# First projection weights in the room of the bulk pieces, and the last layer's matrix built in the last attention unit

## The chip, the cores and the metric

One core of a Trainium2 chip runs the whole program in one launch. The metric is the device time of an execution in microseconds (us); lower is better.

## The reference, cut to what matters

Four layers on x of 64 x 32 x 512, each added to x. The first three (per-sequence mixing, LoRA, grouped GELU heads, gated LoRA) matter here only as the "early layers". Then comes attention with a paged cache, and a linear layer with LoRA:

```python
q = rmsnorm(x @ Wq.T) ; k = rmsnorm(x @ Wk.T) ; v = x @ Wv.T      # 32 query, 8 key heads of 128
q, k = rope(q, pos), rope(k, pos)                                   # pos = length + 0..31
o = softmax(mask(q @ [k_cache[pages], k].T / sqrt(128))) @ [v_cache[pages], v]
y = o @ Wo.T
M = W.T + sum_n (2 * lora_weights[n]) * lora_A[n].T @ lora_B[n].T   # what the last layer amounts to
out = x3 + bias + y @ M
```

Products of float32 values are made from two float16 halves each: high and low part, three matmuls (`mm3`).

## The kernel before, in words

**Engines and order.** Each engine has its own in-order list of instructions, written out by hand, and semaphores join them. The program is a row of blocks; at the end of a block all engines meet, and SP waits there for its transfers. The parts are `early_weights`, `early_layers`, `attention` and `last_ffn`.

**Early layers.** The 2048 rows are worked in NG = 4 groups of 512. Beside the layers, ACT and DVE split the caches and the attention weights into float16 halves: 18 pieces of 128 x 1024 per group, first 8 of the caches, then 10 of the weights. SP loads a piece to one of three slots of `bg_raw` (L398), ACT writes its high half and DVE its low half to `bg_split`, and SP stores both to DRAM (L412 for the cache, L415 for `w3_split`). SP runs one loop over the groups: store piece i, load piece i + 3; after piece 11 the next group's x rows; at the end of a group the rows of x3 (L433), once DVE has added the last term (`x_up`). In the last group the last three loads fetch padding, and the x rows of group 0 are read again. The first head pair's ten weight pieces are written in group 0.

**Attention.** NR = 64 units: 4 head pairs (`HP`) by 16 tiles of 4 sequences (`NT`). A unit has J = 8 steps, one for a sequence and a key head. In step j of a unit, PE runs `weigh` (probabilities by V, of the step before), `score` two steps ahead, `turn_probs`, `turn_keys` three steps ahead, in steps 4 to 7 `write_out` of the former unit, and one `slot` of the preparation of the next unit's Q, K and V. The slots are: 0 project K and V, 1 and 2 project Q halves, 3 turn K, 4 and 5 turn the Q halves, 6 products of new keys and queries. Between them DVE does `rope` (which waits for POOL's `tables`), POOL `rotate` (L1021 to L1028), ACT the squares, and ACT and DVE split the turned results in high and low halves (KN, QT). The last unit has no slots. POOL gathers cache pages by an indirect DMA (L1002), four per unit. `scores` (L1194, L1195), `exps`, `sums`, `prob_hi`, `prob_lo` make the probabilities on DVE and ACT, `kt_evac` and `pt_evac` (L1147, L1148) bring turned keys and probabilities to SBUF.

Ahead of the first unit everything is serial: SP issues two constants (L933) and ten weight pieces (L919: K and V, then Q, then WO) to the tile W3; POOL clears VN, waits for the constants, prepares `nw` (L1035, L1038), makes the tables (L1010), issues two gathers, then rotates; DVE makes masks and clears Y (L1310), then does its slots; PE does all seven slots, then turns two keys and makes two scores.

**Last layer.** `last_ffn` loads the small factors, W and the bias (L1500), builds M in two halves `MT` (ABH conversions L1543, L1545 and L1582, four products into four PSUM banks, L1585 adds W into `MF`, L1548 and L1588 split it), and works 16 tiles: `y_hi` (L1538), `y_lo` (L1570), turn (L1619), evacuation (L1554), product, addition of XB (x3 plus bias, POOL L1525) into RS (L1595), store. PE waits for all of MT after the first turn.

## Time and profile before

| | us |
|---|---|
| median of 3 runs | 2928.68 (2925.49 to 2929.84) |
| profiled execution | 2934.7 |
| its span, first to last instruction | 2932.9 |
| PE busy | 2704.8 (92%) |
| DVE, ACT busy | 2088.1, 2092.2 (71% each) |
| POOL busy | 1182.1 (40%) |
| mean granted TensorE clock | 0.975 of full |

The early layers end and attention begins at about 532 us of the span, attention ends at about 2856 us. Idle time of an engine costs something only where the chain that ends last passes through it. The page gives busy shares of the whole span; what happens at the two borders must be read in timelines. A timeline row has start, duration, engine, line, operation, and in brackets the idle time before it with what released it. SPq is SP's queue of DMA issues.

### The profile page before, as it was taken

To read this page: it belongs to the slowest core of one execution; us is meant where nothing else is said; L and a number is where in the kernel's file an instruction comes from. 1 tells how busy PE (TensorE), PEld (TensorE's weight loads), DVE (VectorE), ACT (ScalarE), POOL (GpSimd) and SP (SyncE) were. 2 spreads that over 40 slices of the span, in tenths; PEclk is the share of its full clock that TensorE was granted. 3 is DMA by queue.
4 is the path that set the end of the run, shared out by engine and by line. 5 is a ranking of instruction groups with operands and counts; after the bars stand their busy time and mean duration, and the time that the engine had idled before them with its cause. 6 is when DMAs were issued, how large, how long until landed. Compare 5 with 4: busy or idle time off the path is not lost. (4 is left out here: it accounts for less than half of the span.)

```text
span 2932.9 us, 86191 instructions
## 1 busy us (share of the span) xinstructions
PE 2704.8 (92%) x27500; PEld 1813.8 (62%) x27500; DVE 2088.1 (71%) x5509; ACT 2092.2 (71%) x5577; POOL 1182.1 (40%) x1737
## 2 busy tenths in 40 slices
PE   1889779699999999999999999999999999999987
PEld 1454444366666666666666666666666666666663
DVE  5667767577777777777777777777777777777763
ACT  4545645377777777777777777777777777777762
POOL 4010110354445444444544444444544544444422
PEclk7899999799999999999999999999999999999998
DMA  5646546533333343433333434333334433333324
GB/s 182 194 142 227 179 164 201 205 128 124 118 124 127 118 161 124 155 118 118 120 125 111 170 131 137 118 118 119 127 122 161 155 124 118 118 120 126 122 81 133
DMA packets 116658, 408.20 MB, mean 139 GB/s; under 512 B 16338, under 2 KB 41234, under 8 KB 83090
## 3 DMA queue, kind: packets, MB, share of 16 engines
q0 software_dynamic: 38720, 273.17, 27.4%
q1 hardware_dynamic: 77906, 134.63, 13.9%
q8 instruction: 16, 0.26, 0.0%
q14 instruction: 16, 0.13, 0.0%
HBM read 352.17 MB, written 47.19 MB: 136 GB/s over the span
## 5 line engine op out<-in xcount | busy, mean ns | idle before, releaser
L1194 DVE COPY SS<-SN 128x32 f32<-128x32 f32 x512 | 176.3, 344 | 404.1 <-PE bank L100 383.6
L1207 DVE SCALAR_TENSOR_TENSOR PH<-SS,st,PH 128x544 f16<-128x544 f32 x512 | 461.1, 901 | 2.0 <-ACT PH L1141 1.2
L1141 ACT ACTIVATE PH<-SS,st 128x544 f16<-128x544 f32 x512 | 382.5, 747 | 107.7 <-DVE st L1203 101.1
L98 PE MATMUL bank<-PT,KV 128*128 128x128 f16 x2048 | 370.8, 220 | 34.3 <-ACT PT L1148 34.3
L1099 ACT ACTIVATE SS<-SS,st 128x544 f32<-128x544 f32 x512 | 389.5, 761 | 0.1
L1195 DVE CUSTOM_DVE_ANT_0 SS<-bank,MK,mnew 128x512 f32<-128x512 f32 x512 | 381.0, 744 | 0.0
L1354 PEld LDWEIGHTS bank<-ident,PH 128*128 128x128 f16 x4096 | 290.7, 98 | 130.9 <-issue 18.8
L100 PE MATMUL bank<-PT,KV 128*128 128x128 f16 x2048 | 369.7, 219 | 0.0
L99 PE MATMUL bank<-PT,KV 128*128 128x128 f16 x2048 | 369.7, 219 | 0.0
L1147 ACT ACTIVATE PT<-bank 128x512 f32<-128x512 f32 x512 | 303.1, 592 | 74.0 <-PE bank L1355 73.8
L1354 PE MATMUL bank<-ident,PH 128*128 128x128 f16 x4096 | 341.1, 219 | 1.5 <-DVE PH L1207 1.5
L1113 ACT ACTIVATE junk<-bank 128x128 f32<-128x128 f32 x640 | 177.7, 278 | 229.5 <-PE bank L100 215.3
L1002 POOL DMA_INDIRECT KV<-kv_split,ic x256 | 283.3, 1106 | 118.9 <-issue 106.7
L1333 PE MATMUL bank<-ident,KV 128*128 128x128 f16 x4096 | 314.0, 220 | 0.7 <-ACT KT L1095 0.7
L1095 ACT ACTIVATE KT<-bank 128x512 f32<-128x512 f32 x512 | 309.7, 605 | 6.5 <-PE bank L1333 6.4
L98 PE MATMUL bank<-W,x3T 128*128 128x512 f16 x768 | 292.8, 381 | 9.4 <-DMA W<-w_split 9.3
L99 PE MATMUL bank<-W,x3T 128*128 128x512 f16 x768 | 292.6, 381 | 0.0
L100 PE MATMUL bank<-W,x3T 128*128 128x512 f16 x768 | 292.6, 381 | 0.0
L1001 POOL TENSOR_TENSOR mark<-power 128x1 f32<-128x1 f32 x256 | 49.2, 192 | 543.0 <-PE bank L100 532.7
L98 PEld LDWEIGHTS bank<-PT,KV 128*128 128x128 f16 x2048 | 200.1, 98 | 100.7 <-ACT PT L1148 67.4
L1333 PEld LDWEIGHTS bank<-ident,KV 128*128 128x128 f16 x4096 | 251.6, 98 | 1.5 <-ACT KT L1095 1.0
L1021 POOL TENSOR_TENSOR TK<-TK,T 128x256 f32<-128x256 f32 x64 | 46.5, 726 | 463.4 <-DVE T L1235 463.4
(278 smaller groups left out, 7561.6 us busy)
## 6 DMA issues: line engine op xcount, KB each, us to landing
bg_raw<-in_bulk SPq DMA_DIRECT2D x75, 512.0 KB, 4.5
w_split<-bg_split SPq DMA_DIRECT2D x80, 256.0 KB
W<-w_split SPq DMA_DIRECT2D x40, 512.0 KB, 6.0
kv_split<-bg_split SPq DMA_DIRECT2D x128, 128.0 KB
VN<-VH SPq DMA_DIRECT2D x256, 32.0 KB, 1.8
YT<-in_x SPq DMA_DIRECT2D x5, 1024.0 KB, 6.3
x_rows<-X SPq DMA_DIRECT2D x4, 1024.0 KB, 4.3
KV<-kv_split,ic POOLq DMA_INDIRECT x256, 5.8
```

The lines of the kernel that those rows point to most:

```text
L98: pe.matmul(psum, left(0), right(0), start=first, stop=False, skip_group_check=True)
L99: pe.matmul(psum, left(0), right(1), start=False, stop=False, skip_group_check=True)
L100: return pe.matmul(psum, left(1), right(0), start=False, stop=last, skip_group_check=True)
L1002: pool.indirect_dma_start(KV[:, b, :, :].rearrange("p c n -> p (c n)"), None, kv_rows, bass.IndirectOffsetOnAxis(ic[:, b:b + 1], 0)).then_ ...
L1095: act.activation(KT[:, j % 2, :, :].rearrange("p h k -> p (h k)").bitcast(F32), KTB[:, :], ACT.Copy).then_inc(s["kt_ev"], 1)
L1099: act.activation(SS[:, j % 2, :], SS[:, j % 2, :], ACT.Exp, bias=st[:, j % 2, 0:1], scale=-1.0, accum_out=st[:, j % 2, 2:3]).then_inc(s["e ...
L1141: act.activation(PH[:, j % 2, 0, :], SS[:, j % 2, :], ACT.Copy, scale=st[:, j % 2, 4:5]).then_inc(s["ph_hi"], 1)
L1147: act.activation(PT[:, j % 2, :, 0:CL].bitcast(F32), PTB[:, :].rearrange("p (h k) -> p h k", h=2), ACT.Copy).then_inc(s["pt_ev"], 1)
L1195: dve.tensor_tensor_reduce(SS[:, j % 2, 0:CL], SB[j % 2][:, :], MK[:, j // 2, :], 1.0, mnew[:, j:j + 1], ALU.add, ALU.min, st[:, j % 2, 0: ...
L1207: dve.scalar_tensor_tensor(PH[:, j % 2, 1, :], SS[:, j % 2, :], st[:, j % 2, 4:5], PH[:, j % 2, 0, :], ALU.mult, ALU.subtract).then_inc(s[ ...
L1333: last = pe.transpose(halves[2][:, (h * CC + c) * P:(h * CC + c + 1) * P], KV[:, b, c, k0:k0 + HD], res["ident"][:, :])
L1354: pe.transpose(halves[3][:, (h * CC + c) * P:(h * CC + c + 1) * P], PH[:, j % 2, h, c * P:(c + 1) * P], res["ident"][:, :])
```

## The change

1. One tile `wqkv` of six places (2 x 1024 float16 halves each) now lives through the whole program. The raw buffer of `early_weights` and the tiles `bg_raw` (places 0 to 2) and `bg_split` (places 3 to 5) of the early layers lie in it. Attention reads K/V weights from places 0 and 1 and Q weights from places 2 to 5; WO has a tile of its own.
2. SP's last early group is written out. It drops the re-read of x rows and the three padding loads; instead the first head pair's K/V and Q pieces are loaded: places 0 to 2 after the stores of pieces 15, 16 and 17, then, after the stores have landed, places 3 to 5, and then the rows of x3.
3. In attention's start SP loads only constants and WO. POOL issues indices and two gathers ahead of its wait for the constants. Y is cleared in three parts (a quarter, a quarter, a half) after DVE's slots 0, 2 and 3. PE turns the first two keys before slots 4 and 5, and ACT evacuates them likewise.
4. M is built in the last unit: SP loads lw, A, B and W after the last VN copy; ABH is made in steps 2 and 3; PE makes one product at the end of each of steps 4 to 7 in one bank (PB[0]); DVE adds W in place; the halves of MT follow from steps 5 and 6 on and end beside the last `write_out`. AB, ABH, W and MT lie in `wqkv`. `last_ffn` loads only the bias and the x3 rows, and PE no longer waits for MT.

```diff
+                for slot in range(RB):
+                    sp.wait_ge(split_out[slot], 32 * QP * (GP // RB + 1))
+                for i in range(GP):
+                    store_piece(NG - 1, i)
+                    if i + RB < GP:
+                        load_piece(sp, NG - 1, i + RB, i % RB)
+                    else:
+                        first_weights(i % RB)
                 for slot in range(RB):
                     sp.wait_ge(split_out[slot], 32 * QP * (NG * GP // RB + 1))
-                    sp.wait_ge(bulk_in[slot], 16 * (NG * GP // RB + 1))
+                    first_weights(RB + slot)
+                rows_out(NG - 1)
...
                 for dst, src in consts:
                     sp.dma_start(dst[...], src).then_inc(s["const_in"], 16)
-                load_w(0, WKV_RANGE, "wkv_in")
-                load_w(0, WQ_RANGE, "wq_in")
                 load_w(0, WO_RANGE, "wo_in")
...
+                sp.wait_ge(s["kv_mm"], NR)
+                sp.wait_ge(s["q_mm"], 2 * NR)
+                for dst, src in factors:
+                    sp.dma_start(dst[...], src).then_inc(s["f_in"], 16)
...
                 pool.memset(VN[:, :, :, :], 0.0).then_inc(s["vn_zero"], 1)
+                pool.wait_ge(s["marked"], 1)
+                indices(0)
+                gather(0, 0, True)
+                gather(0, 1, True)
                 pool.wait_ge(s["const_in"], 16 * len(consts))
...
+                    if last and j == 2:                                   # ACT
+                        act.wait_ge(s["f_in"], 16 * len(factors))
+                        act.activation(ABH[:, 0, 0, :], AB[:, 0, :], ACT.Copy).then_inc(s["ab_hi"], 1)
+                    if last and j == 3:
+                        act.wait_ge(s["b_ok"], 1)
+                        act.activation(ABH[:, 1, 0, :], AB[:, 1, :], ACT.Copy).then_inc(s["ab_hi"], 1)
+                    if last and j >= 5:
+                        matrix_hi(j - 5)
...
+                    if last and j == 2:                                   # DVE
+                        dve.wait_ge(s["f_in"], 16 * len(factors))
+                        dve.tensor_scalar(lw2[:, :], lw[:, :], 2.0, None, ALU.mult).then_inc(s["w2x"], 1)
+                        dve.wait_ge(s["w2x"], 1)
+                        dve.tensor_scalar(AB[:, 1, :], AB[:, 1, :], lw2[:, 0:1], None, ALU.mult).then_inc(s["b_ok"], 1)
+                    if last and j == 3:
+                        for i in range(2):
+                            dve.wait_ge(s["ab_hi"], i + 1)
+                            dve.tensor_tensor(ABH[:, i, 1, :], AB[:, i, :], ABH[:, i, 0, :], ALU.subtract).then_inc(s["ab_lo"], 1)
+                    if last and j >= 4:
+                        dve.wait_ge(s["m_mm"], j - 3)
+                        dve.tensor_tensor(WT[:, j - 4, :], PB[0][:, :], WT[:, j - 4, :], ALU.add).then_inc(s["mf"], 1)
+                        if j >= 6:
+                            matrix_lo(j - 6)
...
-                dve.memset(Y[:, :, :], 0.0).then_inc(s["y_add"], 1)
-                dve.wait_ge(s["y_add"], 1)
                 for j in range(7):
                     slot(None, j, 0)
+                    if j in (0, 2, 3):
+                        part = slice({0: 0, 2: NT // 4, 3: NT // 2}[j], {0: NT // 4, 2: NT // 2, 3: NT}[j])
+                        ins = dve.memset(Y[:, part, :], 0.0)
+                ins.then_inc(s["y_add"], 1)
...
+                    if last and j >= 4:                                   # PE
+                        c = j - 4
+                        pe.wait_ge(s["ab_lo"], 2)
+                        if c:
+                            pe.wait_ge(s["mf"], c)
+                        else:
+                            pe.wait_ge(s["sn_ev"], NR)
+                        mm3(pe, PB[0][:, :], lambda h: ABH[:, 0, h, c * P:(c + 1) * P], lambda h: ABH[:, 1, h, :],
+                            True, True).then_inc(s["m_mm"], 1)
-                for j in range(7):
+                for j in range(4):
                     slot(None, j, 0)
-                for m in range(2):
-                    turn_keys(m, 0, m)
+                turn_keys(0, 0, 0)
+                slot(None, 4, 0)
+                turn_keys(1, 0, 1)
+                for j in (5, 6):
+                    slot(None, j, 0)
...
-                for dst, src in ins:                                      # last_ffn
-                    sp.dma_start(dst[...], src).then_inc(s["f_in"], 16)
+                sp.dma_start(bias[:, :], a["bf_rep"]).then_inc(s["bias_in"], 16)
...
-                pe.wait_ge(s["mt_lo"], KC)
```

## Rows read from the trace of the kernel before

**Rows 1.** Head of the page: the span.
```profile
span 2932.9 us, 86191 instructions
```
**Rows 2.** Chain of waits that ended last: start, us, what.
```profile
2858.36 8.55 DMA bias<-in_bf_rep
...
2929.75 0.69 DVE RS L1595
```
**Rows 3.** Timeline of PE, 2835 to 2885: start, us, instruction, idle before.
```profile
2855.14 0.38 PE L100 MATMUL bank<-W,OT 128*128 128x512 f16 x1
2871.22 0.61 PE L98 MATMUL bank<-ABH 128*128 128x512 f16 x1 [15.70 <-DVE ABH L1582]
...
2880.17 0.38 PE L98 MATMUL bank<-MT,YT 128*128 128x512 f16 x1
```
**Rows 4.** Timelines of ACT and DVE in the last block.
```profile
2856.55 1.15 ACT L1538 ACTIVATE YH<-Y 128x512 f16<-128x512 f32 x2 [6.77 <-PEq L914]
2877.82 0.58 ACT L1554 ACTIVATE YT<-bank 128x512 f32<-128x512 f32 x1
...
2857.22 1.29 DVE L1570 TENSOR_TENSOR YH<-Y,YH 128x512 f16<-128x512 f32 x2 [0.97 <-ACT YH L1538]
```
**Rows 5.** Windows of the last block; after the engines: PEclk, DMA share, GB/s.
```profile
2860.00:2861.00 1.00, 0.00 (x0) 0.00 (x0) 0.00 (x0) 0.00 (x0) 0.00 (x0) 0.53 0.64 227
...
2880.00:2882.00 2.00, 2.00 (x12) 0.89 (x10) 0.26 (x1) 1.12 (x2) 0.00 (x0) 0.64 0.00 0
...
2884.00:2930.00 46.00, 45.71 (x295) 23.97 (x293) 18.41 (x29) 14.60 (x26) 18.15 (x14) 1.00 0.53 165
```
**Rows 6.** SP's DMA issues at the first seam; time to landing of L919.
```profile
524.30 0.36 SPq L398 DMA_DIRECT2D bg_raw<-in_bulk  x1
528.10 0.39 SPq L433 DMA_DIRECT2D x_rows<-X  x1
532.86 0.36 SPq L933 DMA_DIRECT2D iota<-in_c_iota  x1
...
DMA to landing us min/median/max: 3.7/13.5/15.8
```
**Rows 7.** Windows of the first seam, same columns as rows 5.
```profile
524.00:527.00 3.00, 2.57 (x12) 1.09 (x12) 1.64 (x3) 1.29 (x3) 0.00 (x0) 1.00 0.76 244
527.00:529.00 2.00, 0.61 (x9) 0.42 (x8) 2.00 (x4) 1.57 (x3) 0.00 (x0) 1.00 0.07 27
529.00:532.00 3.00, 2.01 (x28) 1.38 (x25) 2.64 (x6) 2.05 (x2) 0.00 (x0) 1.00 0.94 350
```
**Rows 8.** Timeline of PE at attention's start.
```profile
540.34 0.61 PE L98 MATMUL bank<-W,x3T 128*128 128x512 f16 x1 [9.33 <-DMA W<-w_split]
...
564.74 0.63 PE L98 MATMUL bank<-KT,QT 128*128 128x512 f16 x1
```
**Rows 9.** Timeline of POOL at attention's start.
```profile
536.22 0.89 POOL L1035 TENSOR_SCALAR nw<-nw 128x64 f32<-128x64 f32 x2 [1.51 <-DMA nw<-in_norm_w]
...
539.28 0.87 POOL L1010 TENSOR_TENSOR tab<-sin,nw 128x128 f32<-128x128 f32 x2
...
542.15 0.97 POOL L1002 DMA_INDIRECT KV<-kv_split,ic  x1 [0.16 <-issue]
...
557.92 1.04 POOL L1028 TENSOR_TENSOR TQ<-TQ,rstd 128x512 f32<-128x512 f32 x1
```
**Rows 10.** Timeline of DVE at attention's start.
```profile
539.28 6.88 DVE L1310 MEMSET Y<- 128x8192 f32 x1 [1.65 <-issue]
...
547.17 0.41 DVE L1233 TENSOR_TENSOR TK<-bank,tab 128x256 f32<-128x256 f32 x1
...
556.67 0.69 DVE L1255 TENSOR_TENSOR QT<-bank,QT 128x512 f16<-128x512 f32 x1 [2.25 <-ACT QT L1134]
```
**Rows 11.** Last unit: PE timeline, POOL timeline; then WT's time to landing.
```profile
2835.19 0.23 PE L98 MATMUL bank<-PT,KV 128*128 128x128 f16 x1 [0.41 <-ACT PT L1148]
...
2824.34 0.95 POOL L1002 DMA_INDIRECT KV<-kv_split,ic  x1 [0.15 <-issue]
...
DMA to landing us min/median/max: 6.2/6.2/6.2
```

More of the change, by code:

```diff
@@ L910, in attention @@
         OB = [banks[4], banks[5]]
+        AB, ABH, WT, MT, lw, lw2 = (last_layer[n] for n in ("AB", "ABH", "WT", "MT", "lw", "lw2"))
+        factors = [(lw, a["lw_rep"]), (AB[:, 0, :], a["Af"]), (AB[:, 1, :], a["Bf"]),
+                   (WT.rearrange("p c n -> p (c n)"), a["Wf"])]
         kv_rows = dram["kv"].rearrange("(r c) n -> r (c n)", c=CC)
@@ L1040, in _ @@
                 tables(0)
-                pool.wait_ge(s["marked"], 1)
-                indices(0)
-                gather(0, 0, True)
-                gather(0, 1, True)
                 for i in range(3):
@@ L1462, in _, with last_ffn @@
                 write_out(NR - 1, range(QH))
-def last_ffn(nc, a, dram, res, banks, halves, Y, out):
-    ER = E * R
+def last_ffn(nc, a, dram, res, banks, halves, Y, MT, out):
     with ExitStack() as ctx:
@@ L1607, in _ @@
             def _(pe):
-                pe.wait_ge(s["ab_lo"], 2)
-                for c in range(KC):
-                    mm3(pe, banks[4 + c][:, :], lambda h: ABH[:, 0, h, c * P:(c + 1) * P], lambda h: ABH[:, 1, h, :],
-                        True, True).then_inc(s["m_mm"], 1)
                 def turn(n, i, first):
```

130 lines of the change are left out of this document (70 added, 60 removed).

## The prediction, on record before the run

> **What bounds the kernel now.** I read the span and the chain of waits first, then the PE timeline and the stage windows at the two seams of the program (early layers to attention, attention to last layer), then the queues at those seams. The span is 2932.9 us [rows 1], the profiled execution's own time 2934.7 us, so 1.8 us lie around the span; the median of the runs shown is 2928.68 us, 6.0 us under the profiled one. I work every term in trace time and subtract the sum from the median. PE is 92% busy, and from the second attention unit to the last unit but one the diff changes no instruction's order, so only the seams can move.
>
> At the last seam PE ends the output product with a matmul of 0.38 us started at 2855.14, then waits 15.70 us for ABH, until 2871.22, and starts the first tile's product at 2880.17 [rows 3]. The chain says why: the bias transfer, last of five input loads, lands at 2866.91, and only then is the matrix built [rows 2]. Y's own halves are ready far earlier: ACT finishes both by 2857.70, DVE both by 2858.51 [rows 4]. From 2884 to 2930 PE is busy 45.71 of 46 us at full clock [rows 5]: the rest of the last layer is PE's pace, 3.03 us a tile (twelve matmuls 0.215 apart and eight transposes, 15 tiles in the 45.5 us to the RS row of [rows 2]).
>
> At the first seam the last group's rows leave SP's queue at 528.10 and the next block starts at 532.86 [rows 6]. PE then waits 9.33 us for W and starts at 540.34; its first score starts at 564.74 [rows 8].
>
> **The last block, minus 20.9 us.** What goes: four loads ahead of bias, two ABH conversions and two subtractions, four products, four additions, eight conversions and subtractions of MT. None is on the path any more. What is late next is turn, evacuation and product of tile 0. YH's first half-pair is complete at about 2857.9 (2857.22 plus half of 1.29) [rows 4]; turn 0 runs 2857.95 to 2858.5, turn 1 to 2859.1, the YT evacuation takes 0.58 [rows 4], so the product starts at 2859.3 instead of 2880.17: 20.9 us earlier. The other cover is XB: bias and two X tiles are now the first three issues. With up to 4.5 us per landing and 1.3 to 1.5 us for POOL's addition, XB of tile 0 is there at 2862 to 2863, when product 0 ends (4.3 us from the start in rows 3 at half clock would be 2863.6). If it came 2 us later, product 2, which needs RS 0, would just begin to wait, so I cost it at nothing, at most 1 us.
>
> The clock decides another 1.7 us. It fell 4.7 us after the last matmul (0.53 in the window 2860 to 2861, so at about 2860.06) and it fell again around 2880.6 (0.64 over 2880 to 2882), where PE had only had sixteen transposes since the four products [rows 5]; product 0 then cost 4.3 us against 2.6 at full clock. After the change PE again has only two turns between 2855.5 and 2859.3, so I take product 0 at half clock as before: difference nothing, bounds minus 1.7 (clock stays) and plus 1.3 (all of product 0 and a turn at half clock). The Trainium skill, "TensorE: Matmul & The Clock Gate", section "HAM oscillation — how this bites in real kernels", says that a wait between bursts puts the array back to half rate and the next burst starts cold. By that rule product 0 is slow and the term stays 20.9; without it the term would be 22.6.
>
> **The last attention unit, plus 4.3 us.** This is what the end pays. (a) The factor loads are queued on SP behind the last VN copy, which leaves about when POOL issues the last gather, 2824.34 [rows 11]. Three short issues of 0.35 to 0.43 us come first, so WT goes out near 2825.9 and lands 6.2 us later if alone [rows 11], at 2832.1. It is not alone: 1 MB of gather lies beside 1.5 MB of factors, 2.5 MB at the 350 GB/s of [rows 7] is 7.1 us, so 2832.4, and at 244 GB/s 2835.5. ACT and DVE meet this wait at the end of step 2, when ACT has just released PE's weighing of step 3, at 2832.1 (one step of 3.07 us before 2835.19 [rows 11]) plus a KT evacuation: 2832.6. Stall 0 to 3 us; I take 0.8. Behind the wait stand ACT's next exponential and DVE's sums, which step 3 needs. The gather's own reader comes at 2834.2, two us past its present landing, and slips at most a us. (b) In steps 0 to 3 PE waits for PT once a step, 0.41 us [rows 11]: ACT sets the pace. ACT's two ABH conversions (0.63 us, 0.5 net of overlap) cost 1.0; DVE's scaling and subtractions fit into its 0.7 us wait for each exponential. (c) In steps 4 to 7 PE writes out the former unit too and is nearly full. Each step gets three more matmuls at 0.215: 0.65 x 4 = 2.6, less waits of some 0.2 in two steps: 2.2. DVE, waiting for each product at a step's tail, adds W in 0.69 and prepares probabilities for the step after next, so that its chain (addition 0.7, sums 0.35, ACT 0.75, its own 0.78, the mask and scores 1.0) has some 1.3 us in hand. (d) After the last weighing DVE has W's last addition and one subtraction ahead of the OT half that PE waits for: 0.3. Sum 0.8 + 1.0 + 2.2 + 0.3 = 4.3; bounds 2.0 (only PE's own products, ACT and DVE hidden) and 7.
>
> **The first seam, minus 4.3 us.** Two things move against each other.
>
> The block starts later. SP now issues, from 524.3, four 512 KB weight loads ahead of the row store where one padding load stood. 1.57 MB more at 350 GB/s for a share of 0.94 [rows 7] is 4.2 us; the engines stood idle for 1.9 us before the store, from 527.1 on (one 512 KB load was through by then), which leaves 2.3 us. The row store lands at 534.5 instead of 532.2, and SP and with it the block start at 535.2. That a transfer is late by what is queued ahead of it is in the trace: ten W loads, issued within 7.5 us, landed 3.7 to 15.8 us after issue [rows 6]. "DMA: Bandwidth & Descriptors" of the Trainium skill, section "Queues, rings and completion order", has each DMA engine take its descriptors in ring order, which speaks against this change; by it the store waits for all four loads, by free overtaking the block would start at 532.9 and the term be minus 6.6. Bounds for the start: 533.4 (only the piece issued last is in the way) and 538 (loads at 244 GB/s).
>
> PE then has its weights and starts at 535.3, not 540.34; even at half clock (5.2 us) K and V are projected at 540.5 and squared at 541.3. The rope of K waits for the tables. POOL waited 1.51 us for nw at 536.22, had tables at 540.15, and spent 3.0 us on indices and two gathers, 540.15 to 543.12 [rows 9]. Now the gathers go first and fill that wait: tables at block start + 8.8 (7.3 + 3.0 - 1.5), so 544.0, where K's rope began at 547.17 [rows 10]. That is 3.2 us earlier, not 5: the tables are the new bound. Rope, rotation and second projection follow at their old distances, with a quarter of Y's zeroing (6.88 us whole [rows 10], so 1.7) fitting before Q's squares; the last rotation, which began its final product at 557.92 and ended at 558.96 [rows 9], ends at 555.6. But DVE has the half of Y's zeroing, 3.4 us, ahead of the first QT half: free at about 556.5, against 556.67 before [rows 10]. PE turns the second Q half at 557.3, 1.7 us earlier than before (559.0), the KN products follow at 559.8. The two key turns that stood between them and the first score (561.55 to 564.74, with ACT's evacuations) are already done under the Q rotations: the gathers they need were issued at 538.9. So the score starts at 560.5 against 564.74 [rows 8]: 4.2 to 4.3 us. WO's loads, VN's copies and Y's zeroing lie beside this.
>
> Nothing else is charged: the last group's missing re-read of X and two padding loads fell where no engine waited for them, and the three seams between head pairs show no wait for W.
>
> **Sum.** -20.9 + 4.3 - 4.3 = -20.9 us. 2928.68 - 20.9 = 2907.8 (profiled: 2934.7 becomes about 2913.8). About 0.2%, 6 us, is what this measurement tells from no change.
>
> **Rivals.**
> Warm and uncrowded: the clock holds at the last seam (-1.7) and the store is hardly delayed (-2): 2904.1. For it: PE has two turns in the gap; against: rows 5 show the fall after just that.
> The seam gives nothing: the store lands 4 us later still, or half the zeroing and the tables take turns holding DVE; first-seam term 0: 2912.1. For it: W loads landing after 15.8 us [rows 6]; against: they had 5 MB to move.
> The last unit becomes a chain: if each of steps 4 to 7 runs PE 3.8, DVE's addition and sums 1.0, ACT 0.75, DVE 0.78 one after another, 6.3 us instead of 3.4, that costs 11.7 rather than 2.2: 2917.3. For it: DVE blocks in order on PE's product; against: a step's slack of 1.3 us.
> Slower: the clock stays at half through the last block, since PE enters it without the 16 us of products that come before now. A tile at half clock costs 6.06 us, 3.03 more; from the seventh such tile on the whole gain is gone, with all fifteen left the time is 2907.8 + 45.5 = 2953.3. Against: 2884 to 2930 holds 1.00 once PE is full, a state it reaches after one product.
> The change doing nothing would need the matrix still to be waited for; nothing in the block names it any more.
>
> **Chances.** Forecast (2905.5 to 2911) 0.53, warm 0.20, seam gives nothing 0.16, chain 0.08, slower 0.02, nothing 0.01. Faster 0.97, within 0.2% 0.01, slower 0.02. The range 2902 to 2915 leaves out the chain's upper part and the clock case, and below it both bounds at once.
>
> **What would show it.** PE's idle before tile 0's turn near 2.5 us, not 15.7, and product 0 about 2.7 us after the block's start; granted clock in that product. A wait of ACT or DVE for WT in step 2. Steps 4 to 7 longer by 0.5 to 0.65 each. The row store landing near 534.5, POOL's tables 8.8 us after the block's start as K rope's releaser, QT held by a zeroing, the first score 25.3 us after the block's start (31.9 now). I am wrong if steps in the middle change, if the matrix's steps cost over 7 us, or if the block starts past 538.

## The result, and the profile after

The changed kernel takes 2896.78 us (median of 4 runs, 2893.71 to 2898.69) where the kernel before takes 2928.75 on the same chip: ratio 0.9887, 95% interval 0.9872 to 0.9902. Repeated in a later measurement it was 2895.51 against 2925.35, ratio 0.9901 (0.9887 to 0.9915). The forecast was 2907.8 with a range of 2902 to 2915, so the kernel is faster as said, by 32 us instead of 21, and the time lies under the range. The profiled execution took 2893.7 us, its span is 2891.9.

Page of the changed kernel, the span and the chain that ended last:

```profile
span 2891.9 us, 86041 instructions
...
## 4 chain that ended last, share of the span: by engine, by line
PE 2%; DVE 0%; ACT 0%; issue 0%
PE bank L109 0%; PE bank L111 0%; PE bank L110 0%; PE bank L1680 0%; DVE YH L1651 0%; DVE RS L1661 0%; ACT YH L1627 0%; ACT YT L1635 0%
```

The bias transfer is gone from the chain [rows 2]: the last block is now turns, products and evacuations from its start on.

I cut both traces at three marks that each kernel has: the start of the attention's block (SP's first issue in it), the first copy SS<-SN of DVE, and the first low half of the last unit's probabilities (DVE's eighth PH<-SS,st,PH from the end). The table is worked out from starts in the trace, in us; it holds the later runs too.

```
                   early   block to    first copy to   from there
                   part    first copy  last unit       to the end
before             532.9   33.5        2254.8          111.8
before, again      534.8   34.8        2248.9          109.6
after              535.5   27.5        2234.4           94.6
after, again       537.5   27.5        2234.4           94.8
pad64_before       533.3   33.1        2246.8          109.1
first_only         532.7   29.5        2233.7          107.1
last_only          537.8   32.2        2243.9           96.2
p_pool             535.7   26.0        2246.2           92.9
p_loads            534.0   40.4        2234.6           94.4
p_order            538.5   30.0        2233.7           94.7
pool_alone         533.4   40.7        2234.5          107.3
delay_pad64        533.7   37.3        2239.4          109.8
min_before         531.1   33.9        2261.5          111.6
fin_again          536.2   29.1        2234.3           93.3
best_again         532.8   28.1        2233.6           93.3
```

Two stretches did what the forecast said of them. The end (last unit and last block) gained 17.2 us by the first pair of profiles and 14.8 by the second, where 16.6 was said; the first seam gained 3.4 and 4.6, where 4.3 was said. The early part moves by some 6 us from one trace to the next, with the old first seam (531.1 to 537.8) as with the new one (532.7 to 538.5), so a difference of 2 or 3 us there between two single traces proves little. The third column is the surprise: 14.5 to 20.3 us went in some 60 attention units whose instructions stand in the same order in both kernels.

**The middle.** The time from one Y<-bank addition of DVE to the next is one unit. In the kernel before, units take 35.37, 35.60 or 35.83 us (11, 12 and 36 of 59; 4, 46 and 9 in its second profile); after, all 59 take 35.37, in both profiles. PE's work is the same. One row of the groups of instructions differs, DVE's copy of the new keys' scores, first as it is before, then after (busy us and mean ns behind the bar):

```profile
L1194 DVE COPY SS<-SN 128x32 f32<-128x32 f32 x512 | 176.3, 344 | 404.1 <-PE bank L100 383.6 <-DVE mnew L1263 18.5
```

```profile
L1259 DVE COPY SS<-SN 128x32 f32<-128x32 f32 x512 | 125.6, 245 | 387.0 <-PE bank L111 366.3 <-DVE mnew L1328 18.2 <-issue 0.3
```

A copy of 128x32 does not need 344 ns. Timeline of DVE and POOL in a unit of 35.60 us of the kernel before:

```profile
702.95 1.07 DVE L1194 COPY SS<-SN 128x32 f32<-128x32 f32 x1
703.94 0.74 DVE L1195 CUSTOM_DVE_ANT_0 SS<-bank,MK,mnew 128x512 f32<-128x512 f32 x1
...
704.81 1.01 DVE L1207 SCALAR_TENSOR_TENSOR PH<-SS,st,PH 128x544 f16<-128x544 f32 x1
...
702.94 1.04 POOL L1028 TENSOR_TENSOR TQ<-TQ,rstd 128x512 f32<-128x512 f32 x1
```

and at the same place of a unit after:

```profile
697.95 0.18 DVE L1259 COPY SS<-SN 128x32 f32<-128x32 f32 x1
698.04 0.75 DVE L1260 CUSTOM_DVE_ANT_0 SS<-bank,MK,mnew 128x512 f32<-128x512 f32 x1
...
698.92 0.78 DVE L1272 SCALAR_TENSOR_TENSOR PH<-SS,st,PH 128x544 f16<-128x544 f32 x1
...
697.95 1.08 POOL L1077 TENSOR_TENSOR TQ<-TQ,rstd 128x512 f32<-128x512 f32 x1
```

The reader is to see that both engines start within 10 ns of each other. If POOL is first, DVE's 0.18 us copy ends only with POOL's instruction, 1.07 us; if the copy is first, POOL's instruction takes 1.08 instead of 1.04. The probabilities behind it (PH) start 1.86 us behind the copy in the one case and 0.97 in the other, and 0.23 us of that reaches the unit's end. That one of DVE and POOL holds the other back for a whole instruction is in the Trainium skill, "SBUF — State Buffer", section "SBUF: two separate sides", as an exclusive port pair: the first to start has it, the other waits for the whole instruction. The rows agree where POOL is first, 1.07 us of copy beside 1.04 us of POOL; where the copy of 0.18 us is first, POOL's row is only 0.04 us longer. And by the recorded starts the copy is sometimes first though it starts some ns behind POOL, as the end of this section shows.

There is a first tie of the kind, at 11.48 us of a unit, with POOL's multiplication of TK. Timeline of DVE and POOL there in the kernel before, in a unit of 35.60 us and then in one of 35.83:

```profile
690.05 0.64 DVE L1194 COPY SS<-SN 128x32 f32<-128x32 f32 x1 [1.76 <-PE bank L100]
...
690.04 0.61 POOL L1028 TENSOR_TENSOR TK<-TK,rstd 128x256 f32<-128x256 f32 x1
...
796.64 0.18 DVE L1194 COPY SS<-SN 128x32 f32<-128x32 f32 x1 [1.76 <-PE bank L100]
...
796.64 0.66 POOL L1028 TENSOR_TENSOR TK<-TK,rstd 128x256 f32<-128x256 f32 x1
```

Here the fast copy makes the slow unit: POOL's gather behind it then takes 1.18 us instead of 1.57, POOL comes 0.35 us earlier to its next rotation, and two later copies fall into POOL's instructions (1.53 and 0.49 us). So three lengths of a unit come from two ties of a few ns: 35.37 with the copy waiting at the first tie and first at the second, 35.60 with it waiting at both, 35.83 with it first at the first. In the eleven traces that have POOL's new order of the first seam no unit is of the last kind; of the eight with the old order six have some. Starts within the unit in ns, means over some 60 units, for eleven of the nineteen traces:

```
                POOL starts   copy starts   copy minus   units of
second tie      (mean)        (mean)        POOL, ns     35.37 / 35.60 / 35.83
before          24371.3       24377.7        3 to 10     11 / 12 / 36
before, again   24366.6       24377.3        5 to 17      4 / 46 /  9
pad64_before    24365.4       24377.4       -2 to 17      2 / 57 /  0
last_only       24365.2       24377.2        5 to 17      4 / 54 /  1
p_pool          24366.1       24377.4       -1 to 15      3 / 55 /  1
delay_pad64     24370.1       24372.6       -2 to 8      39 / 20 /  0
after           24384.2       24377.3      -15 to 1      59 /  0 /  0
after, again    24382.1       24377.0      -13 to 2      59 /  0 /  0
first_only      24377.3       24373.0      -12 to 5      59 /  0 /  0
p_loads         24380.3       24377.5      -12 to 8      58 /  1 /  0
pool_alone      24379.1       24376.5       -8 to 7      58 /  1 /  0
```

In all nineteen, at either tie, the copy goes first where it starts up to some 6 ns behind POOL and waits where it starts later (the largest lead that still went first was 7, the smallest that waited 4).

### The profile page after: what moved, and what is told of

It reads as the page before. It is cut to its first block and busy times, and to the rows that moved or that the text cites. A ratio compares the mean times of both kernels' runs of the same rounds, so it can differ in the third digit from the quotient of the medians.

```text
span 2891.9 us, 86041 instructions
## 1 busy us (share of the span) xinstructions
PE 2685.2 (93%) x27500; PEld 1813.2 (63%) x27500; DVE 2042.1 (71%) x5511; ACT 2095.6 (72%) x5577; POOL 1239.6 (43%) x1737
## 5 line engine op out<-in xcount | busy, mean ns | idle before, releaser
L1259 DVE COPY SS<-SN 128x32 f32<-128x32 f32 x512 | 125.6, 245 | 387.0 <-PE bank L111 366.3
L1051 POOL DMA_INDIRECT KV<-kv_split,ic x256 | 298.1, 1164 | 107.0 <-issue 77.2
L109 PE MATMUL bank<-wqkv,x3T 128*128 128x512 f16 x768 | 292.7, 381 | 6.5 <-PEq L407 5.1
L110 PE MATMUL bank<-wqkv,x3T 128*128 128x512 f16 x768 | 292.4, 381 | 0.0
L111 PE MATMUL bank<-wqkv,x3T 128*128 128x512 f16 x768 | 292.3, 381 | 0.0
```

The source lines that it names most:

```text
L109: pe.matmul(psum, left(0), right(0), start=first, stop=False, skip_group_check=True)
L110: pe.matmul(psum, left(0), right(1), start=False, stop=False, skip_group_check=True)
L111: return pe.matmul(psum, left(1), right(0), start=False, stop=last, skip_group_check=True)
L1051: pool.indirect_dma_start(KV[:, b, :, :].rearrange("p c n -> p (c n)"), None, kv_rows, bass.IndirectOffsetOnAxis(ic[:, b:b + 1], 0)).then_ ...
```

## The experiments

**Where the tiles stand.** The first theory: the change allots two 32-byte tiles ahead of the attention's, so that these stand 64 bytes higher. One run gives the kernel before that shift, the other takes it from the changed kernel.

```
+        ctx.enter_context(nc.sbuf_tensor("pad", [P, 16], F32))
         attention(nc, a, dram, res, banks, halves, Y)
```

> The kernel before, with one unused tile of 64 bytes a partition ahead of the attention's tiles, so that these stand 64 bytes higher, as they do in the changed kernel; no instruction differs. Layout theory (the 20.3 us that the middle units lost come from where the tiles stand, which shortens POOL's power on 128x2 from about 0.725 to 0.721 us and so lets POOL's rotation start ahead of DVE's third copy in every unit): all units take 35.37 us where they now take 35.37, 35.60 or 35.83, the copies' sum falls from 176 to about 126 us, and the time is 2928.7 - 20 = about 2909 (2905 to 2915). Rival A (the other order of work at the seams, or the phase in which the first unit starts, does it): units as before, 2928.7 within 3. Rival B (program code and semaphore numbers): units as before, 2928.7 within 3.

> The changed kernel with its two small tiles lw and lw2 (32 bytes a partition each) allocated behind the attention's tiles instead of ahead of them, so that these stand at the addresses of the kernel before; the same instructions in the same order. Layout theory: the units mix again (35.37, 35.60, 35.83), the copies' sum is near 176 us, and the time is 2896.8 + 11 to 20 = 2908 to 2917. Rivals A and B (order at the seams, phase, program code): units 35.37 throughout and 2896.8 within 3.

Measured: 2923.84 beside 2925.54 (ratio 0.9996, 0.9986 to 1.0006) and 2896.39 (0.9904, 0.9888 to 0.9921). In the first, 57 of 59 units take 35.60, in the second 58 take 35.37. The theory falls: the addresses don't decide.

**One seam each.** first_only builds the matrix behind the attention as before; last_only has the old first seam.

```
first_only:                                   last_only:
 last_ffn(): as before, with its five loads    SP: ten W loads in the attention's block
-last unit: f_in, ABH, m_mm, mf, MT            POOL, DVE, ACT, PE: old order of the first seam
```

> The changed kernel with the last layer's matrix built behind the attention as before; the early loads of the first weights and the order of the first seam stay, and so do the tiles' addresses. What the last part of the change gave is then missing: by the two traces the last block took 76.4 us before and 53.8 after (-22.6), and the stretch from the last unit's first product to the block 33.6 before and 38.9 after (+5.3), so 2896.8 + 17.3 = about 2914 (2911 to 2917). The last block should fall back to half clock for its first products. Layout theory: units of 35.37 throughout. Rival (the middle's gain belongs to the last unit's new work, by way of program code): units mix, some 20 us more, about 2934.

> The changed kernel with the first seam as before: the first projection weights load in the attention, and SP's, POOL's, DVE's and PE's order there is the old one; the matrix in the last unit stays, and so do the tiles' addresses. Theory: the first seam gave 3.4 us at the first score (and 0.5 at the last early product counted otherwise), so 2896.8 + 3.4 = 2900.2 (2898 to 2903), units of 35.37 throughout. Rival A (the seam's new order sets the phase from which all units run at 35.37): the units mix again and the time is some 20 us more, about 2920. Rival B (the first seam gives nothing that lasts): 2896.8.

Measured: 2908.52 (0.9949, 0.9931 to 0.9966) and 2908.67 (0.9939, 0.9923 to 0.9956). first_only has 59 units of 35.37; last_only has 54 of 35.60. So the middle's gain belongs to the first seam's edits. Both times missed what was expected: last_only lies between its theory (2900.2) and its rival A (about 2920), with the units of the rival. The end of first_only costs 12.6 us more than that of the changed kernel, where 17.3 was expected; the clock does fall back, as its windows show (PEclk is third from the end), and PE waits for the matrix:

```profile
2838.00:2842.00 4.00, 0.00 (x0) 0.00 (x0) 1.08 (x3) 1.15 (x2) 0.41 (x1) 0.50 0.52 201
2842.00:2850.00 8.00, 4.79 (x20) 2.01 (x20) 5.60 (x8) 2.92 (x6) 3.04 (x2) 0.67 0.01 3
```

```profile
2843.98 0.61 PE L109 MATMUL bank<-ABH 128*128 128x512 f16 x1 [13.69 <-DVE ABH L1646]
```

That wait is 15.70 us in [rows 3] and 13.69 here and in the second profile of the kernel before: the old end varies from run to run, by the landing of its loads.

**Another form of the copy.** The values stay the same.

```
-dve.tensor_copy(SS[:, j % 2, CL:CL + S], SN[:, j, :])
+dve.tensor_tensor(SS[:, j % 2, CL:CL + S], SN[:, j, :], SN[:, j, :], ALU.min)
```

> The kernel before with DVE's copy SS<-SN written as a TENSOR_TENSOR, the minimum of SN with itself: the same values by another form of instruction. Theory of the port: a COPY of f32 waits for a POOL operation under way (0.18 us free, 0.64 to 1.54 with one), and this TENSOR_TENSOR doesn't, as DVE's other TENSOR_TENSORs of the units overlap POOL's freely. All 512 then take 0.15 to 0.3 us, neither tie is there, no unit takes longer than 35.37, and as the two copies that still wait in a unit of 35.37 don't any more, perhaps less: 2928.7 - 20 = 2909 or below (2895 to 2912). Rival (the wait isn't of the form; every DVE instruction waits in that place): the sum of this line stays near 176 us and the time within 3 of 2928.7. Rival 2 (the wait passes on to the next DVE instruction, CUSTOM_DVE_ANT_0 behind it): this line falls, that one rises by as much, and the time stays.

Measured: 2940.49, slower (1.0049, 1.0035 to 1.0063). Groups of DVE:

```profile
L1194 DVE TENSOR_TENSOR SS<-SN 128x32 f32<-128x32 f32 x512 | 199.3, 389 | 411.8 <-PE bank L100 390.9 <-DVE mnew L1263 18.6
```

The theory that the wait is of the copy's form alone falls: with both inputs in SBUF a TENSOR_TENSOR waits just so, 1.55 and 0.50 us in the two places of a unit where the copy took 1.53 and 0.49, and 0.19 where it is free. (The same section of "SBUF — State Buffer" in the Trainium skill counts such an instruction in, against a POOL instruction that reads SBUF, and the durations agree.) But the run shows the price of the first tie. The new form moved POOL's multiplication of TK from 11.470 to 11.487 in the unit, DVE came first in all 59 units, and all of them took 35.84 or 35.85: the slow kind throughout, 12.6 us more in the middle than the second profile of the kernel before.

**POOL moved by itself.** First a clear of 128x1 between the power and the multiplication, which changed nothing.

> The kernel before with the unused 64 bytes (units of 35.60 us in its profile), and one more instruction: in a unit's third rotation POOL clears one column (128x1) between the power and the multiplication by it. Theory of the second tie: units of 35.60 are those in which POOL's multiplication TQ<-TQ,rstd starts some 8 ns ahead of DVE's copy SS<-SN (offsets 24.369 and 24.378 in the unit), so that the copy takes 1.06 us; where POOL starts 1 ns behind it (24.381 and 24.380) the copy takes 0.18 and the unit 35.37. POOL's extra instruction of about 0.1 us then makes the kernel faster: the copy at 24.38 takes 0.18, units 35.37 (up to 35.45), and the time is 2923.8 - 60 x 0.23 = about 2910 (2907 to 2915). Rival (the order of the two is a sign and not the cause, the units' length comes from elsewhere): units stay 35.60, 2923.8 within 3. Rival 2 (POOL is what bounds the unit there, and 0.1 us more on it is 0.1 us more in each unit): 2930.

Measured: 2924.35 (0.9994, 0.9979 to 1.0008), POOL's second-tie start at a mean of 24.369. Its units are 13 of 35.37, 35 of 35.60 and 11 of 35.83. The clear took 0.09 us inside a gap of 0.14 and did not move POOL, so this tested nothing. Then an instruction that fills the gap:

```
                     pool.tensor_tensor(rstd..., ALU.pow)
+                    if i == 2:
+                        pool.tensor_scalar(nudge[:, :], ssq[:, h0:h0 + nh], ...)
                     pool.wait_ge(s["turned"], n * 3 + i + 1)
```

> The kernel before with the unused 64 bytes, and in each unit's third rotation one more TENSOR_SCALAR of POOL (128x4, 0.19 us) between the power and the multiplication by it. The clear of 128x1 tried before took 0.09 us and lay whole in the 0.14 us that POOL stands between the two, so the multiplication still started at offset 24.368 and nothing was tested; this one is longer than that gap and should put it at 24.42 to 24.46. Theory of the second tie (over ten traces DVE's copy waits where it starts more than 6 ns behind POOL's multiplication, and goes first, in 0.18 us, where it starts up to 6 ns behind it or ahead): the copy at 24.375 goes first in all units, these take 35.37 to 35.42 where they took 35.60, and the time is 2924 - 11 to 14 = 2910 to 2913, though POOL does 12 us more work. Rival (the order is a sign only): 2924 within 3. Rival 2 (POOL's 0.05 us of delay is paid by the path in each unit): 2927.

Measured: 2914.24 (0.9963, 0.9949 to 0.9977). Its rows, groups of POOL and of DVE:

```profile
L1028 POOL TENSOR_SCALAR nudge<-ssq 128x4 f32<-128x4 f32 x64 | 12.3, 192 | 0.0
```

```profile
L1198 DVE COPY SS<-SN 128x32 f32<-128x32 f32 x512 | 144.1, 282 | 391.1 <-PE bank L100 370.1 <-DVE mnew L1267 18.5
```

POOL does 12.3 us more work and the median is 10 us lower. (The profiled run is the slowest of the five, 2921.99: its middle is 7.4 us shorter than that of pad64_before, the same kernel without the instruction, and its first seam 4.2 us longer, so how the 10 us of the medians came about no trace shows.) The multiplication did not move to 24.42 as expected: the gap took up nearly all of the 0.19 us, and it started 5 ns later, DVE's copy 5 ns earlier. Those 10 ns turned the tie in 39 of 59 units. That is the cause shown: the order at the tie sets the unit's length, in this trace as in all others, and a path through POOL would have made the units longer, not shorter. How to move the tie was not foreseen.

**Which edit of the first seam.** One edit taken out of the changed kernel in each.

```
p_pool:   POOL's indices(0), gather(0, 0), gather(0, 1) behind tables(0) again
p_loads:  the first weights loaded in the attention's block again, SP's loop whole
p_order:  PE and ACT: seven slots, then the keys, again
```

> The changed kernel with POOL's order of the first seam as before (indices and the first two gathers behind the tables), nothing else. If this edit is what keeps the second tie on the fast side in the middle: units of 35.60, some 14 us more, about 2911, with the copy at 24.38 waiting about 1.06 us. If it is another edit: units of 35.37, and about 2897 plus what the seam loses (0 to 2).

> The changed kernel with the first weights loaded at the start of the attention as before, and SP's last early group back in its loop; the order of POOL, DVE, ACT and PE in the first seam stays the new one. If this edit is what turns the second tie: units of 35.60, about 2897 + 14 + 3 to 5 for the seam = 2915. If not: units of 35.37, 2900 to 2902.

> The changed kernel with PE's and ACT's order in the first seam as before (all seven slots, then the keys), nothing else. If this edit is what turns the second tie: units of 35.60, about 2912. If not: units of 35.37, 2896 to 2900.

Measured, one run each: 2902.55, 2905.11, 2898.72. Units of 35.60 in p_pool (55 of 59), of 35.37 in p_loads (58) and p_order (59). (p_pool is faster than the 2911 expected although its middle is 11.8 us longer: its seam took 1.5 us less and its end 1.7.) Its copies in p_pool, as in the kernel before:

```profile
L1259 DVE COPY SS<-SN 128x32 f32<-128x32 f32 x512 | 175.2, 342 | 388.9 <-PE bank L111 368.0 <-DVE mnew L1328 18.5 <-issue 0.3
```

So POOL's order is needed. (The clearing of Y was not taken out by itself.) Is it enough? The kernel before, with those four lines moved and nothing else:

```
+                pool.wait_ge(s["marked"], 1)
+                indices(0)
+                gather(0, 0, True)
+                gather(0, 1, True)
                 pool.wait_ge(s["const_in"], 16 * len(consts))
...
                 tables(0)
-                pool.wait_ge(s["marked"], 1)
-                indices(0)
-                gather(0, 0, True)
-                gather(0, 1, True)
```

> The kernel before with POOL's four lines (a wait, indices, two gathers) ahead of the constants' wait and the tables instead of behind the first tables, and nothing else: the only part of the change that p_pool took out. If this order alone settles the second tie: units of 35.37 (58 of 59) where the kernel before has 35.60 and some 35.83, 11 to 14 us less in the middle, POOL's multiplication at offset 24.375 or later instead of 24.365 to 24.371, and a time of 2925 - 12 = about 2913 (2909 to 2918; in this seam the gathers now run ahead of the weights' loads, which in p_loads held the projections for some 7 us, so up to 7 us of it can be lost there). If it needs another part of the change beside it (the weights' room, the addresses, the clearing of Y): units of 35.60, 2925 to 2932.

Measured: 2918.70 (10 runs; 0.9981, 0.9971 to 0.9990), where about 2913 (2909 to 2918) was expected. Its groups of DVE, and its timeline of PE:

```profile
L1194 DVE COPY SS<-SN 128x32 f32<-128x32 f32 x512 | 126.0, 246 | 390.4 <-PE bank L100 369.7 <-DVE mnew L1263 18.2
```

```profile
551.22 0.61 PE L98 MATMUL bank<-W,x3T 128*128 128x512 f16 x1 [5.53 <-DMA W<-w_split]
```

It is enough: 58 of 59 units take 35.37 and the middle takes 2234.5 us, as in the changed kernel. Nor is it the time at which the units begin: the first copy comes at 574.1 us here, at 563.0 in the changed kernel and at 561.7 in p_pool, whose units are of the other kind. What it gains there, 14.4 by the second profile of the kernel before, it gives back for the greater part in the seam, 40.7 us instead of 33.5 to 34.8, because the gathers now run ahead of the W loads and the second projection waits 5.53 us for them. p_loads shows the like (5.14 us of wait, 40.4). With the weights already there, as in the changed kernel, the order costs nothing of the kind.

**Both kernels once more, and two better ones.** fin_again issues the factors' loads ahead of the last unit's fourth values copy; best_again does that, stores the last rows ahead of the weights of places 3 to 5, and clears Y in four parts, the first ahead of the slots.

```
 for i in range(2):
     for b in range(BT):
+        if i == 1 and b == BT - 1:
+            sp.wait_ge(s["kv_mm"], NR)
+            sp.wait_ge(s["q_mm"], 2 * NR)
+            for dst, src in factors:
+                sp.dma_start(dst[...], src).then_inc(s["f_in"], 16)
         new_values(NR - 2 + i, b, False)
         copy_values(i, b)
```

> The changed kernel with the four loads of the last layer's factors issued ahead of the fourth copy of the last unit's values (behind the same waits for the projections), some 8 us earlier than now. Theory: in the last unit ACT and DVE waited 1.18 and 1.15 us for these loads at 2809.98, PE 2.19 us behind ACT at 2813.22 (0.41 before), and the granted clock then fell for 3.4 us, which is 1.7 us of work; with the loads landed by then both go: the stretch from the last unit's first weighing to the block takes 38.9 - 1.8 - 1.7 = 35.4, and the time is 2896.8 - 3.5 = 2893.3 (2892 to 2895.5). Rival A (the stall goes and the clock falls still): -1.8, 2895.0. Rival B (the +5.3 us of the last unit are the added work itself): 2896.8. Units of 35.37 as long as the second tie stays as it is; if its order turns, 14 us more whatever else.

> The changed kernel with three edits: the factors' loads earlier as above (-3.5); in the first seam the store of the last rows issued ahead of the weights of places 3 to 5, so that it lands ahead of them (block start 535.47 to about 533.3, -2.2); the clearing of Y in four parts of 1.8 us, the first ahead of the first slot, so that the second half of QT waits for no part of 3.5 us (-1.7). Sum -7.4: 2889.4 (2887 to 2893). Rival A (the weights of places 3 to 5, now later, hold the query projections at 545 us): the first seam gives nothing or loses 1 to 3 us, 2893 to 2896. Rival B (the first seam's time turns the second tie and the units go back to 35.60): 14 us more, about 2903.

> The changed kernel once more, beside the two versions made from it, and its second profile. Ratio to the kernel before 0.989 as before (2893 if the kernel before is at 2925). Units of 35.37 throughout, if the second tie is settled by POOL's order of the first seam in every execution; if the order of the tie is drawn anew in each execution, this profile may show 35.60 or a mix, and p_pool's verdict is then worth nothing.

> The changed kernel with the factors' loads 8 us earlier, beside the changed kernel on one chip: 3.0 us less than it, by the stretch from the last unit's first weighing to the block, 40.7 to 37.8 us in the two profiles. If the difference of the medians is within 1 us instead, the stretch's gain is given back in the last block, whose length the profiles show as 53.9 or 55.5 us.

> The version with the three edits (factors' loads earlier, store of the last rows ahead of the weights of places 3 to 5, Y cleared in four parts) beside the changed kernel on one chip: 3.0 us of the last unit and 0.6 us of the first seam (block start to first copy 27.5 to 26.9) plus 1.5 to 2.5 for a block that starts earlier: 4 to 6 us less than the changed kernel, ratio to the kernel before about 0.9870. If only the last unit counts, 3.

> The kernel before once more, for a second profile: its first one (span 2932.9) lay above all its other runs (2922 to 2930), and its units were of 35.37, 35.60 and 35.83 us, 36 of 60 of the last kind. If the share of 35.83 (first tie lost by DVE, 0.23 us each over 35.60) makes the spread from run to run, this one should show a time near 2925 and 5 to 15 units of 35.83; if the mix is fixed by the kernel, again some 36 and a time near 2933.

fin_early and best gave 2893.11 (0.9891) and 2890.72 (0.9879), in another measurement than the changed kernel. The 2893.11 of fin_early is the 2893.3 that was expected, but by luck: its clock fell where that of fin_again does, below. Side by side on one chip: kernel before 2925.35, changed 2895.51, fin_again 2894.53 (0.9892, 0.9878 to 0.9906), best_again 2890.67 (0.9879, 0.9865 to 0.9893), and the second profile of the kernel before came from a run of 2929.87. best_again beats both kernels; against the changed one it is 4.8 us, its four runs (2889.51 to 2890.94) all under the lowest of the changed kernel (2894.27). fin_again gains only 1 us, inside the spread. The reason is in these rows. Timeline of PE, then windows, of fin_again:

```profile
2814.14 0.23 PE L109 MATMUL bank<-PT,KV 128*128 128x128 f16 x1 [0.89 <-ACT PT L1202]
```

```profile
2814.00:2818.00 4.00, 3.86 (x43) 2.80 (x44) 3.91 (x11) 3.75 (x10) 0.00 (x0) 1.00 0.00 0
...
2840.00:2844.00 4.00, 3.91 (x12) 1.47 (x12) 0.69 (x1) 1.57 (x4) 1.75 (x2) 0.57 0.29 85
```

PE's wait in the last unit fell from 2.42 us, in the changed kernel's run beside it, to 0.89 and the clock held there, so the last unit up to the block is 3.2 us shorter than in the changed kernel beside it (37.8 against 41.0). But in the last block the clock now fell in the first product (0.57 between 2840 and 2844), and that gave 1.7 us back: 55.5 from the block's start to the end against 53.8. Neither goes with the version alone. The last block took 53.9 us in best and 55.5 in best_again, which are the same kernel; windows of both, 3 to 7 us after the block's start:

```profile
2833.50:2837.50 4.00, 4.00 (x26) 2.10 (x25) 1.98 (x3) 2.14 (x5) 2.72 (x2) 1.00 0.17 62
```

```profile
2835.20:2839.20 4.00, 4.00 (x12) 1.47 (x11) 0.69 (x1) 1.23 (x3) 2.71 (x2) 0.59 0.15 57
```

And in p_pool the clock held behind a wait as long as that of the changed kernel (timeline of PE, then a window):

```profile
2823.73 0.23 PE L109 MATMUL bank<-PT,KV 128*128 128x128 f16 x1 [2.17 <-ACT PT L1197]
```

```profile
2824.00:2828.00 4.00, 4.00 (x44) 2.70 (x42) 3.50 (x10) 3.75 (x10) 0.00 (x0) 1.00 0.00 0
```

The second profile of the kernel before explains part of that kernel's spread: 36 of 59 units were of 35.83 us in a run of 2934.7 us and 9 in a run of 2929.9, and the middle differs by 5.9 us. Why the latter still lies above the median of 2925.35 beside it stays open.

## Why the prediction was right and wrong

**The step that failed** is in its first part: "from the second attention unit to the last unit but one the diff changes no instruction's order, so only the seams can move". The order of each engine's instructions is indeed the same, and the middle moved by 14.5 to 20.3 us in the profiles. What was missing is that DVE and POOL race afresh in every unit, at offsets of 11.48 and 24.37 us, and that in the kernel before one of the two races went the slow way in 47 of 59 units (55 in its second profile), by less than 20 ns. The prediction did name "if steps in the middle change" as a sign of being wrong, but it gave the middle a term of nothing and no bounds, and no rival had it. The row that said so was there to be read: 344 ns on average for a copy of 128x32 whose free instances take 180. In medians the forecast's own sum leaves 2928.75 - 20.9 = 2907.8 against 2896.78, 11.0 us short; pool_alone, which is the middle's gain alone, is 5.7 us faster in medians after 6 to 7 lost in its seam, so an estimate of 12 to 13: about the missing 11. What stays open is how POOL's order of work in the first seam moves POOL by some 10 ns in the later units. All traces with the new order have its power on 128x2 at 719 to 721 ns and the second tie's multiplication at 24.375 or later; all with the old order have 722 to 725 and 24.371 or earlier (min_before, without a copy at the second tie, aside). Where that comes from was not found.

**Last block, -20.9, was -22.6.** The chain of the changed kernel (start, us):

```profile
2838.11 0.64 ACT YH L1627
2838.77 0.70 DVE YH L1651
2839.52 0.63 PE bank L1680 x8
2840.18 0.61 ACT YT L1635
2840.83 0.39 PE bank L109
2841.22 0.22 PE bank L110
```

Product 0 starts 2.72 us after the block's first conversion, where 2.7 was said, and nothing of the matrix stands ahead of it. The size was off by the clock's term, 1.7: the products follow each other 0.22 apart, full rate, where half rate was taken. It is a choice between two levels that goes either way: full in both profiles of the changed kernel, half in both of the version with early factors, and one of each in best and best_again. The rule on bursts in the Trainium skill, "TensorE: Matmul & The Clock Gate", section "HAM oscillation — how this bites in real kernels", as I applied it ahead of the result, gave the wrong level here (1.00) and the right one there (0.57).

**Last unit, +4.3, was +5.3.** From the third mark of the table to the block 35.4 us became 40.7. Timelines of ACT, DVE and PE of the changed kernel, then a window of it:

```profile
2809.98 0.63 ACT L1224 ACTIVATE wqkv<-wqkv 128x512 f16<-128x512 f32 x1 [1.18 <-DMA wqkv<-in_Wf]
...
2809.98 0.15 DVE L1363 TENSOR_SCALAR lw<-lw 128x1 f32<-128x1 f32 x1 [1.15 <-DMA wqkv<-in_Wf]
...
2813.22 0.23 PE L109 MATMUL bank<-PT,KV 128*128 128x128 f16 x1 [2.19 <-ACT PT L1197]
```

```profile
2814.00:2818.00 4.00, 4.00 (x29) 2.73 (x26) 2.98 (x9) 3.35 (x9) 0.00 (x0) 0.57 0.00 0
```

The wait for WT in step 2 is there, 1.18 where 0.8 was taken, within the stated 0 to 3. What was not in the sum is what followed: PE stands 2.19 us instead of 0.41 [rows 11], and in the four microseconds behind that the granted clock is 0.57. The other versions part the 5.3. With the loads early (fin_again) the stretch takes 37.8 us, so the matrix's own work costs 2.4 where (b) to (d) said 3.5; in p_pool, with the wait but without the fall, it takes 39.1, so the late loads cost 1.3 where 0.8 was said; and the fall of the clock costs the other 1.7, where nothing was said. That 5.3 came out near 4.3 is thus partly luck, and so is the sum of the end, 17.2 beside 16.6: the clock gave 1.7 in the last block and took 1.7 in the last unit. The chain rival (11.7 for steps 4 to 7) did not come.

**First seam, -4.3, was -3.4 and -4.6.** Timelines of SP, PE and DVE of the changed kernel:

```profile
523.94 2.30 SPq L440 DMA_DIRECT2D wqkv<-w_split  x4
...
527.40 0.39 SPq L437 DMA_DIRECT2D x_rows<-X  x1
...
535.47 0.34 SPq L980 DMA_DIRECT2D iota<-in_c_iota  x1
...
535.51 0.59 PE L109 MATMUL bank<-wqkv,x3T 128*128 128x512 f16 x1 [5.06 <-PEq L407]
...
544.19 0.42 DVE L1298 TENSOR_TENSOR TK<-bank,tab 128x256 f32<-128x256 f32 x1 [1.86 <-POOL tab L1059]
...
554.04 3.47 DVE L1397 MEMSET Y<- 128x4096 f32 x1 [0.80 <-issue]
557.43 0.63 DVE L1320 TENSOR_TENSOR QT<-bank,QT 128x512 f16<-128x512 f32 x1
...
561.37 0.59 PE L109 MATMUL bank<-KT,QT 128*128 128x512 f16 x1
```

The block starts 2.6 us later (2.3 said), PE starts at once, the tables release K's rope 8.7 us after the block's start (8.8 said), and the half of Y's clearing holds QT. Mis-sized was that last step, of the term for the first seam: the clearing begins 0.8 us late, so QT is at 557.43 where 556.5 was said, and the first score comes at 561.37, 3.4 us earlier instead of 4.2. best_again takes up both findings: with the store ahead of three of the weights its block starts at 532.8 (532.4 in the profile of best), where the four traces of the changed kernel and of the same seam with early factors have 535.5 to 537.5. But first_only, with the changed kernel's order of loads and store, has 532.7 too, and last_only, with the old one, 537.8: that the 2.6 us of later start are the price of the four loads is likely by the other traces and not shown.

**The rivals.** "Warm" named the clock that did hold (-1.7) but with it a store hardly delayed, and the block came 2.6 us later. The others did not come.

## What to carry to other kernels

In a loop, compare the mean of each small instruction with its shortest instance. Where the mean is double, find which engine's long instruction it waits behind, and by how many nanoseconds it lost: such a tie can be decided alike in nearly every turn, it can be turned by an edit far away, and no reasoning on order or on the critical path will price it. When a forecast rests on "this part is unchanged", give such a part a range of (price of the tie) x (number of turns), here 60 x 0.23 us each way, which was as large as most terms of the sum. And where loads are needed one after the other, their order counts as much as their start: the same four lines gained 14 us in the loop and lost 6 to 7 where the weights came behind the gathers.

## What the runs showed of the hardware

- A DVE copy within SBUF waits for a POOL multiplication within SBUF that is first: the copy of 0.18 us took 0.64 beside POOL's 0.61, and 1.07 beside its 1.04. The copy goes first if it starts up to some 6 ns behind POOL. A TENSOR_TENSOR with both inputs in SBUF waits as a COPY does (1.55 and 0.50 us in the places where the copy took 1.53 and 0.49).
- With 12.3 us more work on POOL the median was 10 us lower, and 39 of 59 units were 0.23 us shorter.
- Four lines of POOL's work moved ahead once changed POOL's mean start at the second tie by 8 to 13 ns over some 60 later turns of a loop (pool_alone beside the two profiles of the kernel before).
- After a wait of 2.19 us in the midst of dense work PE's granted clock was 0.57 over 2814 to 2818; after one of 0.89 us (fin_again) it stayed at 1.00 over 2814 to 2818, but so it did after one of 2.17 us in p_pool, over 2824 to 2828. In the last block it was 1.00 in one profile of best and best_again's kernel and 0.59 in the other.
